# A graph layer's head: order of loads, place of the id scan, pieces of the table store, and one normalised block of four on GpSimd

### Which function is being tuned?

```python
h = relu(layernorm(x))                                # per node
xp = concat([h[src], edge_attr]) @ W_proj.T + b       # per edge
e = sum(xp.reshape(-1, 4, 32) * attn, -1)
alpha = softmax of e over the edges of one dst
h_neigh = segment_sum(xp * alpha, dst)
out = x + layernorm(relu((h_neigh + h) @ W_out.T + b_out)) * gamma + beta
```

### What was edited?

x is loaded in seven pieces (cuts at groups 0, 1, 2, 4, 8, 13, 19) instead of six; the bias load moves from ScalarE's queue to SyncE's after the second piece; the ids follow the fourth piece and are loaded as 112 and 13 rows instead of 125; the four loads that only the tail needs move to SyncE behind all of x. The compare of the ids moves from slot 1 to 7, the scan from 2 to 8, the block offsets from 5 to 10, the positions from 8 to 14. The table is stored in pieces of two groups instead of five. In groups 0 to 5 and 14 to 23 GpSimd normalises the last block of four, in two operations, and ScalarE three.

```diff
-        x_cuts = [0] + list(range(GRP, max(NC - 4 * GRP, GRP + 1), 5 * GRP)) + [NC]
+        x_cuts = sorted({min(c, NC) for c in (0, GRP, 2 * GRP, 4 * GRP, 8 * GRP, 13 * GRP, 19 * GRP)} | {NC})
-        t_cuts = sorted(set(range(0, NG, 5)) | {NG - 1, NG})
+        t_cuts = sorted(set(range(0, NG, 2)) | {NG - 1, NG})
+        DQ_PIECE = min(3, len(x_cuts) - 2)
+        dq_cuts = [0, NS // 16 * 16, NS] if NS % 16 and NS > 16 else [0, NS]
-        SCAN_SLOT, BASE_SLOT, IDS_SLOT = 2, 5, 8
+        SCAN_SLOT, BASE_SLOT, IDS_SLOT = 8, 10, 14
+        def on_pool(g):
+            return group(g)[1] == GRP and not SCAN_SLOT - 2 <= g < IDS_SLOT
...
         @block.sync
                 if i == 1:
+                    sp.dma_start(bias[:, 0:D], b_proj.to_broadcast([P, D])).then_inc(s_w, 16)
                     sp.wait_ge(s_w, 16 * WLOADS)
-                    sp.dma_start(dq_v[0:NS, :], dq).then_inc(s_dq, 16)
+                if i == DQ_PIECE:
+                    for r0, r1 in zip(dq_cuts, dq_cuts[1:]):
+                        sp.dma_start(dq_v[r0:r1, :], dq[r0:r1, :]).then_inc(s_dq, 16)
+            sp.dma_start(wo[:], wo_t).then_inc(s_wd, 16)
+            sp.dma_start(bo[:], b_out).then_inc(s_wd, 16)
+            sp.dma_start(gam[:], gamma.to_broadcast([P, D])).then_inc(s_wd, 16)
+            sp.dma_start(bet[:], beta.to_broadcast([P, D])).then_inc(s_wd, 16)
...
         @block.gpsimd
+            done = 0
+            for g in range(NG):
+                if g == BASE_SLOT:
+                    block_relative()
+                if on_pool(g):
+                    i = group(g)[0] + GRP - 1
+                    col = h[:, i * D:(i + 1) * D]
+                    pool.wait_ge(s_nm, 2 * g + 2)
+                    pool.tensor_scalar(col, col, rstd[:, i:i + 1], nmr[:, i:i + 1], ALU.mult, ALU.add).then_inc(s_pn, 1)
+                    done += 1
+                    pool.wait_ge(s_pn, 2 * done - 1)
+                    pool.tensor_scalar(col, col, 0.0, None, ALU.max).then_inc(s_pn, 1)
...
         @block.tensor, transposes
                 pe.wait_ge(s_ac, g + 1)
+                if on_pool(g):
+                    pe.wait_ge(s_pn, 2 * sum(on_pool(i) for i in range(g + 1)))
...
         @block.vector
-                if sl in (0, 1):
-                    weight_columns(sl)
+                if sl in (1, 2):
+                    weight_columns(sl - 1)
-                    dve.wait_ge(s_dq, 16)
+                    dve.wait_ge(s_dq, 16 * (len(dq_cuts) - 1))
...
         @block.scalar
-            act.dma_start(bias[:, 0:D], b_proj.to_broadcast([P, D])).then_inc(s_w, 16)
-            act.dma_start(wo[:], wo_t).then_inc(s_wd, 16)
-            act.dma_start(bo[:], b_out).then_inc(s_wd, 16)
-            act.dma_start(gam[:], gamma.to_broadcast([P, D])).then_inc(s_wd, 16)
-            act.dma_start(bet[:], beta.to_broadcast([P, D])).then_inc(s_wd, 16)
-                    for i in range(c0, c0 + k):
+                    for i in range(c0, c0 + k - on_pool(sl - 1)):
```

More of the change, by code:

```diff
@@ L177, in gnn_layer @@
         s_ac = sem("s_ac")
+        s_pn = sem("s_pn")
         s_hT = sem("s_hT")
@@ L390, in _, with block_relative @@
                       allow_small_or_imprecise_dtypes=True).then_inc(s_spare, 1)
[L392 to L395, removed]
+            def block_relative():
+                pool.wait_ge(s_seg, 7)
+                pool.tensor_tensor(nc_v[0:NS, :].rearrange("p (t e) -> p t e", e=P),
+                                   base[0:NS, :].unsqueeze(2).to_broadcast([NS, TILES, P]),
+                                   c_v[0:NS, :].rearrange("p (t e) -> p t e", e=P), ALU.subtract).then_inc(s_rel, 1)
+            done = 0
[10 more added lines that the diff above has]
+                    pool.tensor_scalar(col, col, 0.0, None, ALU.max).then_inc(s_pn, 1)
             pool.wait_ge(s_segt, 1 + NBT)
```

### What does the profiler show before the change?

The page is one execution under the profiler, slowest core; times in us unless marked ns, Lnnn a source line. Parts: engine busy times, 40 slices in busy tenths (PEclk is TensorE's granted clock), DMA queues, the critical chain, the costliest instruction groups (busy, mean ns, idle before and its releaser), DMA issues.

```text
span 4301.3 us, 90047 instructions
## 1 busy us (share of the span) xinstructions
PE 3579.0 (83%) x21236; PEld 3116.5 (72%) x21236; DVE 3102.0 (72%) x9417; ACT 2395.6 (56%) x5081; POOL 3069.2 (71%) x3233
## 2 busy tenths in 40 slices
PE   4588888888888888888888888888888888888868
PEld 3477777777777777777777677777777777777757
DVE  6567777777777777777777777777777777777756
ACT  5255555555555555555555555555555555555535
POOL 0777777777777777777777777777777777777745
PEclk9678878888888888888888988877888788888879
DMA  5633333334334343333433334333334333343334
GB/s 131 153 79 81 86 79 83 82 80 88 79 81 86 79 88 80 84 84 79 88 80 82 85 79 87 78 77 86 81 80 87 79 82 83 80 87 80 80 114 128
DMA packets 204876, 374.57 MB, mean 87 GB/s; under 512 B 74703, under 2 KB 138848, under 8 KB 196496
## 3 DMA queue, kind: packets, MB, share of 16 engines
q0 software_dynamic: 103136, 217.83, 23.7%
q1 hardware_dynamic: 100202, 154.02, 15.3%
q10 hardware_dynamic: 1282, 0.46, 0.1%
HBM read 346.20 MB, written 25.88 MB: 87 GB/s over the span
## 4 chain that ended last, share of the span: by engine, by line
PE 45%; issue 15%; DVE 14%; DMA 13%; POOL 9%; DVEq 3%; ACT 1%; SPq 1%; POOLq 0%; ACTq 0%
PE ps L544 28%; PE ps L496 12%; DMA work<-table_dram,meta 11%; POOL work L408 9%; DVE U L866 5%; DVE ext L769 1%; DVE work L846 1%; PE ps L597 1%; DVEq L853 1%; PE ps L598 1%; DVE suf L755 1%; DVE work L716 1%; DVEq L866 1%; DVE carry L778 1%; DVE ccomp L782 1%
## 5 line engine op out<-in xcount | busy, mean ns | idle before, releaser
L408 POOL DMA_INDIRECT work<-table_dram,meta x3125 | 2954.8, 946 | 1076.0 <-issue 918.8
L544 PE MATMUL ps<-work,selmem 128*128 128x133 f32 x12500 | 2163.8, 331 | 221.4 <-DVE U L866 118.1
L544 PEld LDWEIGHTS ps<-work,selmem 128*128 128x128 f32 x12500 | 1907.2, 231 | 360.3 <-DVE U L866 275.8
L866 DVE TENSOR_TENSOR U<-U,ps 128x266 f32 x3125 | 1327.2, 425 | 594.4 <-PE ps L544 492.8
L1063 ACT ACTIVATE selmem<-selmem 128x768 f32<-128x768 f32 x1125 | 895.3, 796 | 1297.0 <-PE ps L544 1270.4
L1057 ACT ACTIVATE selmem<-iota,ncrel 128x256 f32<-128x256 f32 x3125 | 1354.6, 493 | 1.2 <-issue 1.2
L496 PE MATMUL ps<-we,work 64*128 64x132 f32 x6250 | 1181.5, 328 | 40.2 <-DVE work L716 28.1
L496 PEld LDWEIGHTS ps<-we,work 64*128 64x128 f32 x6250 | 939.5, 219 | 224.9 <-issue 99.9
L716 DVE TENSOR_TENSOR work<-work,ps 128x396 f32<-128x396 f32 x1125 | 590.1, 525 | 213.9 <-DMA work<-table_dram,meta 209.6
L846 DVE TENSOR_TENSOR work<-work,ps 128x384 f32<-128x384 f32 x1125 | 576.4, 512 | 0.0
L530 PE MATMUL ps<-r,hot 1*128 1x4 f32 x250 | 60.2, 309 | 171.7 <-DVE r L822 165.7
(11 more groups left out here) (112 smaller groups left out, 1921.8 us busy)
## 6 DMA issues: line engine op xcount, KB each, us to landing
work<-in_ef SPq DMA_DIRECT2D x125, 800.0 KB
work<-table_dram,meta POOLq DMA_INDIRECT x3125
seg<-in_seg SPq DMA_DIRECT2D x125, 50.8 KB
neigh_dram<-U SPq DMA_DIRECT2D x1, 6272.0 KB, 25.3
U<-neigh_dram SPq DMA_DIRECT2D x24, 256.0 KB, 3.2
out_h<-selmem SPq DMA_DIRECT2D x24, 256.0 KB, 2.5
table_dram<-U SPq DMA_DIRECT2D x4, 1320.0 KB, 7.1
meta<-in_meta SPq DMA_DIRECT2D x125, 37.5 KB
```

What stands on the lines that cost most here:

```text
L408: pool.indirect_dma_start(G[q][:, t, 0:TW], None, table, bass.IndirectOffsetOnAxis(ap=meta_sb[q][:, t:t + 1], axis=0)).then_inc(s_gat[q][c ...
L544: mm = pe.matmul(agg_ps[t % 3][:, b * UW:(b + 1) * UW], sel[cc % 3][:, t - cc * CT, b * P:(b + 1) * P], G[pe_slot[0]][:, t, :], start=True ...
L866: dve.tensor_tensor(two, two, agg_ps[t % 3][:, 0:2 * UW], ALU.add).then_inc(s_acc, 1)
```

### How fast was the old version?

| what | value |
|---|---|
| median of 3 runs | 4306.51 us |
| profiled execution: its own time | 4303.38 us |
| profiled execution: its span | 4301.3 us |
| busy share PE, DVE, ACT, POOL | 83%, 72%, 56%, 71% |
| first gather issued (POOL) | 114.77 us |
| clear of U after the table is stored (DVE) | 116.28 to 127.31 us |
| GpSimd gathers, all | 3125, 2954.8 us busy |

### What did the forecast say?

Everything waits for the table before the edge loop, whose pace stays; ScalarE limits steady slots. Table ending near 87 us plus about 7.5 puts the gather near 95, 20 us earlier: 4287 us, range 4275 to 4298.

### Did it help?

The kernel needs nearly the same time, 0.47% less.

The changed kernel takes 4282.96 us (median of 20 executions, 4265.89 to 4316.51) beside 4306.08 us for the kernel before (20 executions): a ratio of 0.9953, 95% interval 0.9935 to 0.9971, so 0.29 to 0.65% faster. Timed again in a later series, beside the kernel before on one chip, the ratio was 0.9962 (0.9943 to 0.9981).

The account below looks back on a forecast made before the run.

Parts of the forecast that it names:

- The sum: Head before the edge loop: table ends near 87 us, first gather near 95, 20 us earlier, giving 4287 us.
- between the table and the gather: From the table's end to the first gather: 8.54 us before, about 7.5 with the last large store halved.
- the 13 slots of 2.3 us: Table slots from about 51 us: 13 at 2.3 us each, then a drain of 6, ending near 87 us.
- the later place: Ids asked for in slot 7 behind 1 MB of x land during slots 2 to 6; DVE's idle 17.07 us goes.
- Taking one block in four off ScalarE: Steady slots: one block to GpSimd takes 0.43 us off ScalarE; DVE then limits near 2.0, saving 0.2 to 0.4.
- The rival: GpSimd's new operations hold DVE in 16 slots and x arrives too late: 25 us lost, 4312 us; slower: 0.02.
- One for one: Edge loop's pace is untouched by the diff, so what the head gives up passes whole into the total.

### Why was the prediction right?

**The main cause.** The kernel is faster because the first gather of the edge loop starts 25.05 us sooner (89.72 us for 114.77) while the loop behind it lasts the same (4013.4 us for 4013.9 in the two profiled executions). About half of it is the load of the target ids. With their early place and their undivided load both put back, DVE again idled 17.00 us for them, the first gather came at 103.18 us, 13.5 later (11.2 later than the 91.96 of a second trace of the changed kernel), and the total was 4302.29 us where the changed kernel took 4284.79 on the same chip. At most some 1.7 us of the 13.5, an estimate from slots of 2.20 us for 1.91, are GpSimd's, which that kernel's formula took out of the first six groups. Without GpSimd's share of the normalising the first gather came 3.6 us later, and with stores of five groups 1.6 us later (91.33 us). These sum to 18.7 us, a little of it counted twice. The rest, about 6, was not undone by itself. In the kernel before, the bias load ended a wait of 6.38 us of DVE, and the ids were asked for at 11.50 us:

```profile
11.50 0.35 SPq L298 DMA_DIRECT2D work<-in_dq  x1
11.56 0.14 DVE L613 MEMSET rowi<- 128x98 int32 x1 [6.38 <-DMA bias<-in_b_proj]
```

In the kernel with early place and undivided load, where the bias and the tail's loads stand in their new places, DVE has no such wait, the ids are asked for at 6.68 us and compared at 24.50 where it was 30.40. Which of the moved loads did this was not separated.

**The sum.** The prediction put the first gather at 95 us and the total at 4287 us; measured were 89.72 and 4282.96, inside its range. The head was mis-sized by 5.3 us. Of this, 3.4 lie before the compare of the ids, put near 27 us and measured at 23.64: the weights were put near 10 us and slot 2 near 14, where TensorE began on the weights at 7.07 and DVE on the third group at 10.84. Another 1.2 lie between the table and the gather, put at 7.5 us and measured at 6.28, and most of the rest is rounding. From the compare to the table's end the sum had 60 us, and 59.8 were measured (23.64 to 83.44), with `nmr` held 4.52 us by the long subtraction as it said. One term of this fits by luck: the 13 slots of 2.3 us. The prediction's own reasoning, 2.20 us less 0.2 to 0.4, gives 1.8 to 2.0; six slots took 2.29 because each also copies positions, which the sum does not mention, and the two full slots behind them took 1.98 and 2.10.

**The step that was right for half its reason.** The prediction gave the whole of the vanished idle time to the later place: asked for behind 1 MB of x, the ids "should land while slots 2 to 6 run". It did not speak of their division into 112 and 13 rows. In the late place with the load undivided they did not land in time: DVE idled 5.96 us before the compare and the first gather came at 95.71 us. So the place alone is worth 7.5 us (103.18 to 95.71, the 1.7 for GpSimd in it), and the division the other 6.0 (to 89.72). In the kernel before, the division alone brought the compare from 30.40 to 21.65 us and the first gather from 114.77 to 104.88. Alone in flight, the undivided load kept a share of 0.32 of the DMA engines busy, 5.1 of 16, at 134 GB/s, in the kernel before (24 to 28 us) as here, and it was there 21.4 us after its issue in the late place and 17.8 in the early one; divided, in the early place, it was there after 9.5 us, with a share of 0.80 to 1.02. The page "DMA: Bandwidth & Descriptors" of the Trainium skill, in "Why a DMA increments its semaphore by 16 and not by 1", says that a transfer is spread over the largest number of engines up to 16 that divides the slowest dimension of both its sides. By that rule 125 rows go on 5 engines, 112 on 16 and 13 on 13, and the share of 0.32 agrees. Only this one division was run.

**ScalarE and GpSimd.** Taking one block in four off ScalarE was forecast to save 0.2 to 0.4 us a slot with DVE the next limit near 2.0. In slots with a position copy it saved 0.39 (2.29 us for 2.68 with all four blocks on ScalarE), and there ScalarE remained the limit, busy 10.00 of 10.00 us. GpSimd's operations were estimated at 0.25 us each and took 0.45 and 0.52, which cost nothing, as ScalarE's three blocks take 1.27.

**The rival.** The strongest way to a loss was that GpSimd's new operations hold DVE as the long subtraction does, and that x, in small pieces, comes too late for the slots after the scan. Beside those operations the addition to the table took 0.77 us as before, and the moments 0.86. What the subtraction holds is `nmr`; none of the head's 25 `nmr` ran beside a short operation of GpSimd (these wait for one and end before the next), so whether they would hold it was not tested. DVE does wait longer for x in its seven pieces (before there were five, not six): 8.4 us in the whole head, for 2.76 before. But all of that lies before the scan, and ids, bias and x together had cost 26.2 us (17.07, 6.38 and 2.76).

**One for one.** That the head's gain passes whole into the total was taken for granted. Among kernels with the changed order of loads it nearly does: 24.8 us more at the first gather (the scan done five times) made the total 25.9 us longer, 11.2 us (early place and undivided load) made it 17.5 longer, and 103.1 us (the scan done sixteen times) made it 88.6 longer. Only the last is clear of one for one: its means differ by 89.1 us, give or take 8, so some 14 us were given back.

Against the kernel before it fits less well. The changed kernel itself was 23.1 us faster in the first series and 14.6 in the second. A head 20.8 us shorter (early place alone) gave 0.9980 (0.9959 to 1.0000), where one for one is 0.9952; 11.6 us shorter (early place, undivided load) gave 1.0004 (0.9983 to 1.0024), where it is 0.9973; 2.0 us longer (the scan done five times) gave 1.0030 (1.0008 to 1.0052), where it is 1.0005. Each is 11 to 13 us longer than its head accounts for, by more than the interval allows. The kernel before with the load divided, 9.9 us shorter in its head, gave 0.9995 (0.9973 to 1.0018), which decides nothing. Why is open, and two explanations were not tested. The head of the kernel before was traced once, in the first series, and may have been shorter in the later ones. Or the loop behind the changed head is some us longer: from the first gather to the tail it lasted 4013.9 and 4007.0 us in the two traces with the old order of loads, and 4003.8 to 4029.5 (mean 4017.0) in nine with the new one. It follows no order with the head's length: 4003.8 was behind the longest head, 4029.5 behind the next.

### What carries over to other kernels?

Look at the DMA share while a slow load is alone in flight: if it stands at a fraction of the engines, as 0.32 here, try dividing the load so that its rows fall evenly on them (112 and 13 rows for 125) before moving it. Moving a load behind other work and making it faster cover for each other, so undo them together as well as one at a time: here either took 7.5 to 9.2 us off, and the second only 4.3 to 6.0. And a head of 115 us in 4300 can be read to a few us from one trace, while of its total 20 executions of either kernel showed 23 us with an interval of about 8 us to either side.

### What did the runs show of the hardware?

Beside GpSimd's long subtraction (5.53 us), DVE's moments (0.87 us for four), reciprocal (0.17) and aggregation (0.38) ran undisturbed and `nmr`, an operation on two tiles, took 4.52 us for 0.13. Beside GpSimd's short operations the addition to the table, whose one input comes from PSUM, took its usual 0.77. The page "SBUF — State Buffer" of the Trainium skill, in "SBUF: two separate sides", says that a DVE operation with two inputs in SBUF and a GpSimd operation that reads SBUF shut each other out for a whole instruction; by that rule, these rows agree.

The head is not the same from one execution to the next. In a second profiled execution of the changed kernel DVE waited longer for the x of the fifth group, and began on it at

```profile
17.81 0.87 DVE L656 BATCH_NORM_STATS2 stats<-h 128x6 f32<-128x128 f32 x4 [4.38 <-DMA h<-in_x]
```

where it had been 15.57 us; its first gather came at 91.96 us for 89.72. So a difference of 2 us at the first gather, as that of the stores, is better read from the stage itself (8.09 us for 6.28).

The totals go with the granted clock: over the 20 executions of the changed kernel the fastest (4265.89 us) had a mean of 0.827 of full speed and the slowest (4316.51 us) 0.811, and the correlation over all 20 is -0.84.
